# Splitting one load of edge destinations, and moving flag and rank work, in a graph network kernel

## The diff under test

The shifted destinations of partitions 1 to 127 are loaded by two transfers, of 112 and of 15 partitions, where there was one of 127. VectorE flags the first edges ahead of the first norm, where it did so behind it; ScalarE copies `rel` ahead of the norm's squares and roots. GpSimd issues two rounds (50 gathers) before the two gathers that serve the first ranks, where it issued one round (25), and VectorE works out the first ranks after two rounds of the first hop, where it did so before that hop. For this the first hop stands in the program apart from the other two.

```diff
+EARLY = 2
 # GpSimd
-            for q in range(GROUPS_IN_BODY):
-                gather_group(0, 0, q, h_table, FEAT)
+            for i in range(EARLY):
+                for q in range(GROUPS_IN_BODY):
+                    gather_group(0, i, q, h_table, FEAT)
             pool.wait_ge(at_ready, 1)
             pool.wait_ge(base_stored, 16)
             gather(dst_at, dst_rows, small_i[0:NT, 0:1], at_gathered)
             gather(small[0:NT, 0:1], base_dram, small_i[0:NT, 0:1], at_gathered)
-            gather_hop(0, 1)
+            gather_hop(0, EARLY)
 # ScalarE
             act.dma_start(dst_now, dst_t).then_inc(dst_loaded, 16)
-            act.dma_start(dst_before[1:P, :], dst_t[0:P - 1, :]).then_inc(dst_loaded, 16)
+            act.dma_start(dst_before[1:P - 15, :], dst_t[0:P - 16, :]).then_inc(dst_loaded, 16)
+            act.dma_start(dst_before[P - 15:P, :], dst_t[P - 16:P - 1, :]).then_inc(dst_loaded, 16)
...
-            std(1)
-            std(2)
             for n, (a, z1) in enumerate(chunks):
                 act.wait_ge(rel_turned, n + 1)
                 nc.scalar.copy(rel[:, a:z1], psum[:, n * 512:n * 512 + z1 - a]).then_inc(rel_copied, 1)
+            std(1)
+            std(2)
 # VectorE
-            layer_norm(0)
-            dve.wait_ge(src_loaded, 32)
-            v.tensor_copy(idx[:, :], src[:, 0:BODY]).then_inc(idx_ready, GROUPS_IN_BODY)
-            dve.wait_ge(dst_loaded, 48)
+            dve.wait_ge(dst_loaded, 64)
             v.tensor_tensor(is_first, dst_now, dst_before, ALU.not_equal).then_inc(flags_ready, 1)
             dve.wait_ge(flags_ready, 1)
             v.tensor_tensor(first_dst[:, :], is_first, dst_now, ALU.mult).then_inc(flags_ready, 1)
             dve.wait_ge(flags_ready, 2)
+            layer_norm(0)
+            dve.wait_ge(src_loaded, 32)
+            v.tensor_copy(idx[:, :], src[:, 0:BODY]).then_inc(idx_ready, GROUPS_IN_BODY)
...
-            dve.wait_ge(at_gathered, 32)
-            step(v.tensor_scalar(below, dst_at, part[0:NT, 2:3], None, ALU.is_lt))
+            def first_ranks():
+                dve.wait_ge(at_gathered, 32)
+                step(v.tensor_scalar(below, dst_at, part[0:NT, 2:3], None, ALU.is_lt))
...
-            with dve.Fori(0, HOPS) as hop:
+            def begin_hop(hop):
                 v.memset(acc[0:FEAT + 1, :], 0.0).then_inc(acc_zero, 1)
...
+            begin_hop(0)
+            with dve.Fori(0, EARLY) as i:
+                for q in range(GROUPS_IN_BODY):
+                    hop_step(0, i, q)
+            first_ranks()
+            rest_of_hop(0, EARLY)
+            with dve.Fori(1, HOPS) as hop:
+                begin_hop(hop)
+                rest_of_hop(hop, 0)
```

More of the change, by code:

```diff
@@ L908, in _ @@
                           base_row.rearrange("o (g e) -> o g e", e=GROUP)).then_inc(regs_ready, 1)
-            dve.wait_ge(at_gathered, 32)
-            step(v.tensor_scalar(below, dst_at, part[0:NT, 2:3], None, ALU.is_lt))
[L912 to L918, removed]
+            def first_ranks():
+                dve.wait_ge(at_gathered, 32)
+                step(v.tensor_scalar(below, dst_at, part[0:NT, 2:3], None, ALU.is_lt))
+                step(v.tensor_tensor(differs[:, 1:P], dst_at[:, 1:P], dst_at[:, 0:P - 1], ALU.not_equal))
+                step(v.memset(differs[:, 0:1], 1.0))
+                step(v.tensor_tensor(below, below, differs, ALU.mult))
+                step(v.tensor_reduce(small[0:NT, 2:3], below, AX.X, ALU.add))
+                step(v.tensor_tensor(small[0:NT, 3:4], small[0:NT, 2:3], small[0:NT, 0:1], ALU.add))
+                v.tensor_copy(small_i[0:NT, 1:2], small[0:NT, 3:4]).then_inc(first_ready, 1)
             def make_picks(g, s, numbers):
@@ L965, in _, with rest_of_hop @@
                     make_picks(g, g, iota_ps)
-                with dve.Fori(0, ROUNDS - 1) as i:
+            def rest_of_hop(hop, first_round):
+                with dve.Fori(first_round, ROUNDS - 1) as i:
                     for q in range(GROUPS_IN_BODY):
```

## The program it belongs to

```python
h = jnp.maximum(_layernorm(x, axis=-1), 0.0)
g = h
for _ in range(3):                                   # the hops
    g = segment_sum(g[src] * edge_weight[:, None], dst, num_segments=12500)
x = x + g
h = jnp.maximum(_layernorm(x, axis=-1), 0.0)
z = jnp.concatenate([h[dst], h[src], edge_attr_32], axis=-1)
msg = sigmoid(z @ Wf + bf) * softplus(z @ Ws + bs)
agg = segment_sum(msg, dst, num_segments=12500)
x = x + relu((agg + h) @ Wm + bm)
```

## Where the time went without the edit

| | |
|---|---|
| median of 3 runs | 16544.45 us |
| the profiled execution: its time, its span | 16577.19 us, 16575.4 us |
| GpSimd busy | 12280.5 us, 74% of the span |
| TensorE matmul busy | 9568.4 us, 58% |
| VectorE busy | 7362.0 us, 44% |
| ScalarE busy | 5533.2 us, 33% |
| gathers of the hops | 9375, 956 ns mean; idle before them 3020.3 us, of which 2888.3 us issue |
| chain that ended last | POOL 66%, issue 25%, DVE 3%, DMA 2% |

### Profiler output for the unedited kernel

One profiled execution on the slowest core, in us unless ns is written; L12 is line 12 of the kernel. 1 busy time (PEld: TensorE's weight loads), 2 busy tenths in 40 slices (PEclk: granted clock), 3 DMA queues, 4 the chain that ended last, 5 costly groups with the idle time before them and its releaser, 6 DMA issues.

```text
span 16575.4 us, 246308 instructions
## 1 busy us (share of the span) xinstructions
PE 9568.4 (58%) x42773; PEld 5560.1 (34%) x42773; DVE 7362.0 (44%) x18684; ACT 5533.2 (33%) x16598; POOL 12280.5 (74%) x12870
## 2 busy tenths in 40 slices
PE   3555555555555555555555555555566666666667
PEld 1222222223222222222322222222255565555556
DVE  3333333333333333333333333333356666666665
ACT  2333333333333333333333333333324444444443
POOL 5777777776777777777677777777767777777775
PEclk6555555555555555555555555555558888888887
DMA  2111111111111111111111111111135555555554
GB/s 53 26 26 26 26 26 26 26 26 29 26 26 26 26 26 26 26 26 26 29 26 26 26 26 26 26 26 26 26 95 167 164 164 163 165 165 163 165 163 116
DMA packets 1072856, 1027.98 MB, mean 62 GB/s; under 512 B 352656, under 2 KB 848304, under 8 KB 1071918
## 3 DMA queue, kind: packets, MB, share of 16 engines
q0 software_dynamic: 403424, 516.30, 13.3%
q1 hardware_dynamic: 668720, 504.52, 10.6%
q10 hardware_dynamic: 386, 4.43, 0.1%
HBM read 987.28 MB, written 36.87 MB: 62 GB/s over the span
## 4 chain that ended last, share of the span: by engine, by line
POOL 66%; issue 25%; DVE 3%; DMA 2%; PE 2%; POOLq 2%; DVEq 1%; SPq 0%; ACT 0%; ACTq 0%
POOL gathered L427 65%; DMA gathered<-src_table,idx 2%; PE psum L716 1%; DVE scratch L1021 1%; DVE acc L939 1%; POOLq L433 0%; POOLq L448 0%; POOLq L432 0%; DVEq L926 0%; POOL first_dst L427 0%; SPq L309 0%; DMA xs<-x 0%; PE psum L822 0%; POOLq L434 0%; DVE scratch L1043 0%
## 5 line engine op out<-in xcount | busy, mean ns | idle before, releaser
L427 POOL DMA_INDIRECT gathered<-h_table,idx x9375 | 8958.8, 956 | 3020.3 <-issue 2888.3
L701 PE MATMUL psum<-pick,msg 128*65 128x128 f32 x18750 | 6398.5, 444 | 5430.8 <-ACT msg L558 5209.3
L939 DVE TENSOR_TENSOR acc<-acc,psum 65x128 f32 (+1 forms) x12500 | 3531.6, 283 | 6713.4 <-PE psum L701 5340.1
L558 ACT ACTIVATE msg<-gathered,w 128x64 f32<-128x64 f32 x9375 | 3261.3, 348 | 8033.9 <-DMA gathered<-h_table,idx 8033.9
L701 PEld LDWEIGHTS psum<-pick,msg 128*65 128x65 f32 x18750 | 2764.1, 209 | 9064.6 <-issue 7238.6
L427 POOL DMA_INDIRECT gathered<-src_table,idx x3125 | 3123.7, 1000 | 956.1 <-issue 928.6
L921 DVE TENSOR_TENSOR pick<-psum,rel 128x640 f32<-128x640 f32 x1875 | 1545.5, 825 | 1225.6 <-issue 1224.1
L791 PE MATMUL psum<-pick,msg 128*64 128x128 f32 x6250 | 966.2, 310 | 1124.1 <-DVE msg L1037 1113.1
L782 PE MATMUL psum<-w_edge,attr 128*128 128x128 f32 x6250 | 1580.7, 339 | 0.0
L780 PE MATMUL psum<-w,scratch 128*128 128x128 bf16 x9375 | 1182.9, 242 | 224.2 <-DMA w<-dst_by_rank 217.2
L791 PEld LDWEIGHTS psum<-pick,msg 128*64 128x64 f32 x6250 | 793.3, 156 | 1236.6 <-issue 1217.8
(11 more groups left out here) (125 smaller groups left out, 2579.0 us busy)
## 6 DMA issues: line engine op xcount, KB each, us to landing
w<-dst_by_rank SPq DMA_DIRECT2D x3125, 96.0 KB
gathered<-h_table,idx POOLq DMA_INDIRECT x9375
first_dst<-rel_rows SPq DMA_DIRECT2D x625, 160.0 KB
gathered<-src_table,idx POOLq DMA_INDIRECT x3125
attr<-attr_t SPq DMA_DIRECT2D x625, 80.0 KB
dst_by_rank<-first_dst SPq DMA_DIRECT2D x15, 672.0 KB, 3.2
h_table<-h SPq DMA_DIRECT2D x42, 224.0 KB
h_table<-h SPq DMA_DIRECT2D x4, 1568.0 KB
```

Of the source, the lines that this page charges most:

```text
L427: pool.indirect_dma_start(out=out_ap, out_offset=None, in_=table, in_offset=bass.IndirectOffsetOnAxis(ap=index, axis=0)).then_inc(done, 16)
L558: nc.scalar.activation(msg[:, q % SLOTS, j, 0:FEAT], gathered[:, k, 0:FEAT], ACT.Copy, scale=w[:, bass.ds(t + j, 1)]).then_inc(slot_free, 1)
L701: pe.matmul(ps_sums[q % SLOTS][0:FEAT + 1, j, :], msg[:, q % SLOTS, j, :], pick[:, q, j, :], start=True, stop=True).then_inc(sums_ready, 1)
L939: v.tensor_tensor(to, to, ps_sum[0:height, j, :], ALU.add).then_inc(sums_added, 1)
```

## Measured

Run time stayed within half a per cent, down by 0.39%.

The changed kernel takes 16485.29 us (median of 7 runs, 16482.55 to 16512.24) where the kernel before takes 16546.32 us (median of 7 runs); the ratio is 0.9961 with a 95% interval from 0.9951 to 0.9972. The medians stand 61 us apart. The times of one kernel fall in two groups some 25 us apart: of 13 further runs of the kernel before, which the experiments are measured against, six lie between 16,542 and 16,548 us and seven between 16,564 and 16,573, with a median of 16563.75. The two profiled executions differ by 93.3 us of span (16575.4 and 16482.1). So the starts of instructions in the hops are the safer reading.

The account below looks back on a forecast made before the run. GpSimd, issuing 9375 gathers one after another, was taken as the bound. A first gather 40 us earlier and a pause of 12 us removed, together 52 us of 16,544, gave 16,491 us, range 16,474 to 16,518.

Parts of the forecast that it names:

- The term for the first gather: Ahead of the first hop: faster loads, flags and norm let the first gather start near 80 us, 40 us earlier.
- loads until 34, two flag passes of 3.4 (6.8): Before the norm: x and destinations, 7.6 MB, loaded by 34 us, then 6.8 us of flagging on top.
- The parts copied from the trace: Up to the first gather: centring the first half 7.0 us, the norm's remainder 22.4, storing the table to the gather 9.8.
- The pause of 12 us: In the first hop: the 11.91 us pause between gathers goes, as picks come before the third group of messages; 12 us.
- The way to no gain: Ahead of the first hop: partition count not the cause, x still at 88, first gather at 134; about 16,546 us.

## Afterwards

### Why the prediction was right, and where its terms were off

The prediction was 16,491 us, from 16,474 to 16,518; 16485.29 us were measured, 61 us under before.

**The main cause is the partition count of one load.** In the kernel before, the shifted destinations of 127 partitions are one transfer, and it runs on one of the 16 DMA engines: from 20 to 40 us and again from 60 to 80 us the share of busy DMA engines is 0.07 and 0.06, at 28 and 26 GB/s. x comes on another queue, but it is late with that load: VectorE reads its first half at 65.16 us and its second at 88.07. Cut into 112 and 15 partitions the same bytes go over 16 and 15 engines (by the packet counts below), 263 GB/s are moved from 20 to 40 us, the first half of x is read at 28.41 us and the second right behind it, and the first gather starts at 67.64 us where it started at 120.26: 52.6 us earlier. GpSimd issues gathers nearly without a break from there to the end of the hops, so this comes off the end. With the split load alone put into the old kernel the first gather started at 67.45 us and the kernel took 16492.85 us; with the whole change but one load of 127 partitions it took 16570.22 us. The kernel before, run beside both, took 16563.75 us: the ratios are 0.9958 (0.9941 to 0.9975) and 1.0002 (0.9992 to 1.0012). That cutting the load, and nothing else, brings x forward is shown (28.18 us with the split alone); that x waits for its turn on the one engine that the load holds is the likely reason, and not shown.

**It is the count, not the number of transfers.** With the cut moved by one partition, to 113 and 14, the load was slow again: 0.06 of the engines busy from 60 to 80 us, first gather at 122.43 us, 16537.26 us in all (one run). The packets on the queue fit this. The queue carries 354 rows in all three kernels (128 of the destinations, 127 shifted, one more, and 98 copies of the last), and the number of its packets changes with the cut: 386 with 127 in one, 400 with 113 and 14, 416 with 112 and 15. The differences are 14 and 30, which is one packet for each engine if the transfers use 1 and 14 engines, or 16 and 15, in place of 1. The Trainium skill, page "DMA: Bandwidth & Descriptors", section "Why a DMA increments its semaphore by 16 and not by 1", gives the rule: a transfer uses the largest number of engines, up to 16, that divides its slowest dimension, and it names 127 partitions as a case of one. The counts of this case agree: by that rule the four transfers of the kernel before use 16, 1, 1 and 14 engines, and 354 and 32 are its 386 packets.

**The term for the first gather was mis-sized.** The prediction put "loads until 34, two flag passes of 3.4 (6.8)" one after the other ahead of the norm, and so the first gather near 80 us, 40 us earlier. The runs showed 52.6. The norm didn't have to wait for all of x: its first half was read at 28.41 rather than 34 (5.6 us), and the second was there by 35.43. And the flags cost nothing: the destinations had landed at 17.5, and both passes were over at 24.4, while VectorE still waited for x. That makes up the 12.4 us between 80 and 67.6. The parts copied from the trace held: the norm's two halves took 29.4 us (29.4 in the sum), the end of the norm to the first gather 9.8 (9.8).

**The pause of 12 us was sized and explained right.** In the kernel before, VectorE works out the first ranks ahead of the clearing of `acc`, and for them it waits for two gathers that stand behind 25 others; the picks come late, the third group of messages waits, and GpSimd waits 11.91 us for free slots:

```profile
162.89 0.29 DVE L911 TENSOR_SCALAR scratch<-scratch,part 98x128 f32<-98x128 int32 x1 [11.20 <-DMA small<-base_dram,small_i]
...
168.02 11.26 DVE L960 MEMSET acc<- 65x13440 f32 x1 [3.04 <-issue]
179.95 2.29 DVE L921 TENSOR_TENSOR pick<-psum,rel 128x640 f32<-128x640 f32 x3 [0.67 <-DVE acc L960]
```

The picks start 59.7 us after the first gather here, and 24.0 us after it in the changed kernel (91.67 and 67.64). With two rounds ahead of the rank gathers, and the ranks behind two rounds of sums, the 36th gather follows after 0.30 us. With the ranks alone put back, and the early flags kept, the picks started 57.2 us after the first gather and 11.08 us of pause returned. So the ranks carry it. With the split load alone the 101st gather came 12.6 us later than with the whole change, with the ranks put back 10.3 us, which leaves about 2.3 us for the early flags and `rel`. That last figure is a difference of two runs, and neither of the two was moved by itself.

**The sum.** At the 101st gather the whole change is 65.9 us ahead (267.99 and 202.08): 53.3 from the split, 12.6 from the rest. Behind the hops it is 65.1 us ahead (12154.38 and 12089.32). The medians of the whole kernel show 61, within the interval of the ratio (46 to 81 us). The prediction's terms add up to 52, which gives 16,492 rather than its 16,491; they fell short by the 12.4 us of the first gather. The interval holds 52 as well as 65, so it is the timeline and not the time that shows the miss.

**The way to no gain** that the prediction named, x still at 88 us and the norm behind late flags, is in the main what the new order does with a load of 127: it measured flags from 81.49 us, the norm right behind them, the first gather at 127.63 and no gain in the end. The prediction had 134 for that gather, since it let the flags wait for x at 88 and not for their own load.

### What to carry to other kernels

Before a load is called slow for its bytes, look at the DMA share: a stretch at 0.06 is one engine of 16, and a partition count such as 127 or 113 is the reason to check first; cutting off enough partitions to leave a multiple of 16 costs one more transfer. When the engine that sets the end runs without a break once it has started, look for what delays its first instruction and for waits that fall between its first ones, since both come off the end nearly whole (here 65.9 us at the 101st gather and 65.1 behind the hops). A reordering that only pays once another wait is gone should be measured with and without that wait: here it was worth 12.6 us at the 101st gather with the load cut and 6.0 without, and the times of whole runs can show neither.

### What the runs showed of the hardware that was not expected

**A scan on VectorE holds up a gather's issue.** A gather takes 0.95 us to issue, but one that meets the scan over 3125 elements takes 6.85 us:

```profile
66.90 6.66 DVE L907 TENSOR_TENSOR_SCAN acc<-acc 1x3125 f32<-1x3125 f32 x1
67.64 6.85 POOL L428 DMA_INDIRECT gathered<-h_table,idx  x1 [66.28 <-DMA h_table<-h]
```

The scan ends at 73.56 and the gather at 74.49, 0.93 us later, about the length of a gather: it looks as if the gather does its work once the scan is over. It is so in all six profiled executions: the gather that meets the scan takes 6.67 to 7.23 us and ends 0.76 to 0.93 us after it. The clearing of `acc`, 11.26 us long, holds up none of the gathers beside it. The Trainium skill, page "SBUF — State Buffer", section "A bandwidth-pool intuition that's wrong (but worth ruling out)", says that a GpSimd transfer waits until a VectorE operation that needs their shared port is done, and then goes on; the gather's end just behind the scan's agrees with it. That this scan needs the port is not shown here. In the changed kernel the scan meets the very first gather and costs it 5.9 us; in the kernel before it met the 17th, which took 7.23 us, and a comparison over 98x3125 elements met the 11th, which took 2.12, so the change adds nothing to this loss.

**The last stage runs at either clock.** The groups of the last products from 16440 us on, in the profiled executions of before and of after (the lines differ by two):

```profile
L822 PE MATMUL psum<-w_out,scratch 65*128 65x64 f32 x196 | 43.1, 414 | 0.0
```

```profile
L824 PE MATMUL psum<-w_out,scratch 65*128 65x64 f32 x196 | 23.7, 274 | 0.0
```

Behind the start of the last gather the granted clock is 0.50 to 0.52 for 60 us in all six profiled executions; 0.50 is the lower level of 1.2 GHz. In four of them it is up again, 0.94 on the mean, in the last 35 us, and from that gather to the end they need 108.9 to 109.3 us. In the other two, of the kernel before and of the new order with one load of 127, it stays at 0.50, and they need 136.8 and 136.9 us. TensorE had been busy alike: 48.7 of the 60 us in the one of before, 48.2 in that of after. The products took 43.1 us in the one and 23.7 in the other. Nothing that the change moves stands in that stage; it is where 27.5 of the 28.2 us lie by which the two profiled executions differ beyond the 65.1 of the hops. What lets the clock come back in one execution and not in the other stays open.
